# A graph layer with its edges sorted in four chunks a direction in place of two

## The chip, the cores and the metric

The kernel runs on one core of a Trainium2 chip. The metric is the time of one execution on the device in microseconds (us), the median of several runs. The engines are TensorE (PE in the profile; PEld is its weight load), VectorE (DVE), ScalarE (ACT), GpSimd (POOL) and SyncE (SP).

## What is computed

One layer over 6250 nodes of 256 features and 100000 edges: layer norm, a gated graph convolution plus a linear attention over all nodes, a residual, then a mixture of 8 experts of which each token takes 2, and a second residual. What the change touches is the convolution's aggregation, cut here to its core:

```python
def _srgnn_conv(x, W, b, src, dst, num_nodes):
    xl = x @ W.T + b
    msgs = xl[src]
    agg = jax.ops.segment_sum(msgs, dst, num_segments=num_nodes)
    cnt = jax.ops.segment_sum(jnp.ones((src.shape[0],), x.dtype), dst, num_segments=num_nodes)
    return agg / jnp.maximum(cnt, 1.0)[:, None]
...
input_in = _srgnn_conv(hidden, W_in, b_in, src, dst, n)
input_out = _srgnn_conv(hidden, W_out, b_out, dst, src, n)
```

It is run twice, once along and once against each edge. Since the linear map commutes with the mean, the kernel sums the raw normalised rows of the neighbours, and a count, and multiplies by the weights afterwards.

## The kernel before

`gps_layer` runs phases one after the other: `normalise` (rows normalised and stored in DRAM as a high and a low part, 514 floats a row, `split_dram`), `weights`, `aggregate`, `update`, `route`, `sort_tokens`, `experts`, `combine`. The change is inside `aggregate` and the sort that it uses.

The 100000 edges lie as 125 partitions of 800. Each direction is cut into `CHUNKS` column ranges of `CC` columns, so there are `NCH = 2 * CHUNKS` chunks. The 6250 nodes are 49 blocks of 128 (`NBLK`). For each chunk the sort puts the edges in order of their target's block:

- **Keys** (`begin`, L1032 to L1047): a dozen operations on [125, CC] tiles split the packed pair of ends into block, row within the block, and the other end.
- **Counts** (`count`, L540 and L659): 56 times (2 rounds of 28), VectorE makes a mask of the edges of one block and TensorE adds it up over the partitions.
- **Bases** (`bases`, 1 round): running sums give each block its first place, and the tables of units and visits; most operations are on one column.
- **Merges** (`merge`, L540, L694 to L696, L608): 56 times (7 rounds of 8), a mask, three matmuls for the place of each edge of the block, and a predicated copy into `pos`.
- **Slots** (`slots`), five operations that split the place into slot and tile.
- **Spread** (`spread`, L629, L636, L711): for each of the CC columns VectorE builds a one-hot of the slot (2 x 128 wide, `to_slot`) and one of the tile (`R.tiles` wide, `to_tile`), and two matmuls add them into two PSUM banks. In the first chunk ScalarE builds every fourth tile one-hot (L980, L984).
- **Fold** (`fold`, L791 to L806): the two banks are turned and compacted into `other`, the row numbers to gather, and `minus`, the row within the target block; then `decoded` is raised.

A *unit* is two tiles of 128 sorted edges. GpSimd gathers a unit with two indirect DMAs of 128 rows (L967) into a ring of four buffers (`RING = 4`); it may issue unit n when SyncE has counted unit n - 4 as free. A *visit* is one pair of a unit and a block that has edges in it: ScalarE makes the one-hot of the target rows (L993, L997), TensorE multiplies it with the unit's rows by four matmuls of 258 and 256 columns (L1127, L1129), VectorE adds the result into `acc` (L1075). The number of visits is fixed at `VISITS`, the units plus 48 and rounded up.

The order is written out by hand in `beside`: the visits of chunk ch go four to a round, and the steps of the sort of chunk ch + 1 stand between them in the same loop on TensorE and VectorE: 2 rounds of counts, 1 of bases, 7 of merges, CC / 8 of spread; rounds that are left over behind the fold hold visits alone. The first chunk is sorted with nothing beside it, and the last chunk's visits run with no sort. The constants that follow from `CHUNKS`:

| | before | after |
|---|---|---|
| chunks (`NCH`) | 4 | 8 |
| columns of a chunk (`CC`) | 400 | 200 |
| units of a chunk (`UNITS`) | 196 | 100 |
| visits of a chunk (`VISITS`) | 244 | 148 |
| width of the tile one-hot (`ETILES`) | 488 | 296 |
| rounds of a chunk (`ROUNDS`) | 61 | 37 |
| rounds of spread | 50 | 25 |

Of the kernel before, what the change touches and what calls it, by code (L numbers as in the profile page):

```python
# [21 lines left out]
I32 = mybir.dt.int32  # L22
U16 = mybir.dt.uint16
ALU = mybir.AluOpType
# [24 lines left out]

CHUNKS = 2  # L50
CC = EC // CHUNKS
UNITS = whole(-(-EP * CC // (UNIT * P)), RING)
VISITS = whole(UNITS + NBLK - 1, RING)
# [669 lines left out]
class DenseDVE(SortDVE):  # L723
# [31 lines left out]
    def column_starts(self, ch, table, table_base, visits, last):  # L755
# [12 lines left out]
        c.after(dve, nc.vector.tensor_scalar(table, at, float(R.bins - 1), float(table_base), ALU.min, ALU.add))  # L768
        c.after(dve, nc.vector.scalar_tensor_tensor(out=R.row[0:1, 0:VISITS], in0=at, scalar=-1.0,
                                                    in1=T.ramp16[0:1, 0:VISITS], op0=ALU.mult, op1=ALU.add))  # L770
        c.after(dve, nc.vector.tensor_scalar(visits, R.row[0:1, 0:VISITS], float(ch * UNITS + 1), None, ALU.add))
        c.after(dve, nc.vector.scalar_tensor_tensor(out=R.row[0:1, 0:UNITS], in0=R.pa[0:1, 0:UNITS], scalar=1.0,
# [129 lines left out]
def aggregate(nc, A, T, acc, s):  # L902
# [5 lines left out]
    with ctx:  # L908
# [14 lines left out]
        one = sb("g_one", [P, 1])  # L923
        ps = ctx.enter_context(nc.psum_tensor("gps", [P, 2, 512], F32))
        block = ctx.enter_context(nc.Block())
        off_ok, landed, free = s("g_off"), s("g_landed"), s("g_free")
# [5 lines left out]
        def _(sp):  # L932
            dst, src = (a.rearrange("(p c) -> p c", p=EP) for a in (A.dst, A.src))
            sp.dma_start(ends[0:EP, :], dst).then_inc(ends_in, 16)
            for t, h in ((R.slot_i, 0), (R.tile_i, 1)):
                sp.dma_start(t[0:EP, :], src[:, h * CC:(h + 1) * CC]).then_inc(ends_in, 16)

            def one_round(ch, i, start):
# [4 lines left out]
                for q in range(RING):  # L943
                    sp.wait_ge(got[q], (i * RING + start) * (UNIT * 16 // RING) + UNIT * 16)
                    sp.sem_inc(landed, 1)  # L945
                    sp.wait_ge(pe_done, last[q] & 1023)
                    sp.sem_inc(free, 1)
# [60 lines left out]
        def _(dve):  # L1008
            c = Count(chain)
# [5 lines left out]
            class Steps:  # L1015
# [3 lines left out]
                def begin(ch):  # L1019


                    if not ch:
                        dve.wait_ge(ends_in, 48)
                        for t, h in ((R.slot_i, 0), (R.tile_i, 1)):
                            both = ends[0:EP, h * CC:(h + 1) * CC]
# [71 lines left out]
        def _(pe):  # L1097
# [15 lines left out]
            def totals(ch):  # L1113
                def total(n, q, g):
# [6 lines left out]
                    pe.wait_ge(hot_ok, n + 1)  # L1121
                    pe.wait_ge(landed, v[0] & 1023)
                    pe.wait_ge(added, n + 1)
# [768 lines left out]
```

## Time and profile before

| | |
|---|---|
| median of 3 runs | 3833.1 us (3828.0 to 3835.6) |
| the profiled execution | 3826.0 us, span 3824.2 us |
| mean granted TensorE clock | 0.866 of 2.4 GHz |
| aggregation in the span | 183.3 to 2716.4 us |

The rows further down come from the profiled execution. Times in them are microseconds from the start of the span. The granted clock of TensorE has two levels, 1.2 GHz (0.50) and 2.4 GHz (1.00); a value between is a mixture of both over the stretch. Where a line names what ended an idle time, "issue" is time in which the engine waited for nothing that the profile shows.

### The profile page before, as it was taken

How to read it: one execution, taken by the hardware profiler on the slowest of the kernel's cores; microseconds unless marked ns; L12 is line 12 of the kernel's file. 1: busy time of each engine (PE TensorE's matmuls, PEld its weight loads, DVE VectorE, ACT ScalarE, POOL GpSimd, SP SyncE). 2: the span in 40 equal slices, each digit the busy share in tenths (PEclk: the TensorE clock that was granted, in tenths of full speed). 3: DMA queues.
4: the chain of work that ended last, by engine and by line, in shares of the span. 5: the costliest groups of instructions: out<-in, count | busy, mean ns of one | idle time of the engine just before them, and what ended most of it. 6: DMA issues, size and time to landing. Idle time of an engine off the chain costs nothing. (4 is left out here: it accounts for less than half of the span.)

```text
span 3824.2 us, 80496 instructions
## 1 busy us (share of the span) xinstructions
PE 2884.8 (75%) x14287; PEld 1842.0 (48%) x14288; DVE 2470.2 (65%) x6553; ACT 1746.8 (46%) x4026; POOL 1937.3 (51%) x1852
## 2 busy tenths in 40 slices
PE   3568987777767777767777756666799999369985
PEld 3322124444434444434444444444577777269984
DVE  5379997888877888878888832222355554754442
ACT  1004544555544555544555555555322222236663
POOL 1010015677765777755777777777200000348884
PEclk9769999999989999989999955555799997579997
DMA  6100015677765777755777777777311112324445
GB/s 211 41 1 0 0 39 149 184 202 201 201 165 145 199 201 201 200 157 158 202 202 201 202 196 210 209 209 209 113 55 55 55 55 68 115 43 74 75 72 111
DMA packets 197975, 514.83 MB, mean 135 GB/s; under 512 B 34133, under 2 KB 77859, under 8 KB 197280
## 3 DMA queue, kind: packets, MB, share of 16 engines
q0 software_dynamic: 148192, 446.07, 44.4%
q1 hardware_dynamic: 49440, 64.95, 5.3%
q10 hardware_dynamic: 288, 3.20, 0.3%
q8 instruction: 20, 0.33, 0.0%
q14 instruction: 35, 0.29, 0.0%
HBM read 473.63 MB, written 46.82 MB: 136 GB/s over the span
## 5 line engine op out<-in xcount | busy, mean ns | idle before, releaser
L967 POOL DMA_INDIRECT rows<-split_rows,other x1568 | 1545.1, 985 | 961.1 <-issue 407.2
L1127 PE MATMUL gps<-rows,hot 128*128 x1952 | 727.2, 385 | 527.8 <-SPq L945 253.6
L993 ACT ACTIVATE apart<-ramp,minus 128x128 f32<-128x128 f32 x1952 | 676.9, 394 | 964.8 <-PE gps L1129 953.5
L1127 PEld LDWEIGHTS gps<-rows,hot 128*128 128x128 f32 x1952 | 435.0, 223 | 922.0 <-issue 921.6
L711 PE MATMUL e_pp<-e_to_tile,e_to_slot 125*128 125x488 f16 x3200 | 844.3, 377 | 25.0 <-DVE e_to_tile L636 11.0
L1075 DVE TENSOR_TENSOR acc<-acc,gps 128x258 f32 x976 | 413.2, 423 | 607.7 <-PE gps L1129 579.0
L629 DVE SCALAR_TENSOR_TENSOR e_to_slot<-ramp,e_colsum,e_parts 125x256 f16<-125x256 f16 x1600 | 751.9, 474 | 2.4 <-DVE e_before L619 1.9
L1129 PE MATMUL gps<-rows,hot 128*128 x1952 | 611.7, 326 | 0.0
L636 DVE TENSOR_SCALAR e_to_tile<-ramp,e_before 125x488 f16<-125x488 f16 x1500 | 536.9, 358 | 0.0
L997 ACT ACTIVATE hot<-apart,g_one 128x256 fp32r<-128x256 f32 x976 | 496.0, 508 | 31.7
L1129 PEld LDWEIGHTS gps<-rows,hot 128*128 128x128 f32 x1952 | 447.6, 229 | 0.7
L711 PEld LDWEIGHTS e_pp<-e_to_tile,e_to_slot 125*128 125x128 f16 x3200 | 214.9, 99 | 390.5 <-DVE e_to_tile L636 245.1
L1531 POOL IOTA token<- 128x98 int32 x1 | 0.2, 206 | 566.4 <-POOLq L1341 566.4
L1655 POOL DMA_INDIRECT x_rows<-y,xhome x112 | 200.8, 1793 | 64.3 <-issue 36.4
L1320 PE MATMUL upo<-whi,thi 128*128 128x512 f32 (+1 forms) x588 | 225.8, 384 | 0.0
L1322 PE MATMUL upo<-whi,tlo 128*128 128x512 f32 (+1 forms) x588 | 209.6, 356 | 0.0
L1321 PE MATMUL upo<-wlo,thi 128*128 128x512 f32 (+1 forms) x588 | 208.5, 355 | 0.0
L1206 ACT ACTIVATE rz<-upo 128x512 f32<-128x512 f32 x49 | 29.3, 598 | 306.6 <-PE upo L1322 306.6
L608 DVE COPY_PREDICATED e_pos<-e_mask,e_pp 125x400 f32<-125x400 uint16 x224 | 135.7, 606 | 51.4 <-PE e_pp L696 40.8
L1641 POOL DMA_INDIRECT xrows<-x_rows,xidx x112 | 115.0, 1027 | 96.7 <-ACT xidx L1664 62.9
L540 DVE TENSOR_SCALAR e_mask<-e_key,ramp 125x400 f16<-125x400 f16 x452 | 137.6, 325 | 23.7 <-PE e_pa L659 17.9
L1723 DVE TENSOR_TENSOR y<-epy,b 128x256 f32<-128x256 f32 x112 | 42.2, 418 | 157.8 <-DMA x_rows<-y,xhome 157.1
(336 smaller groups left out, 4204.6 us busy)
## 6 DMA issues: line engine op xcount, KB each, us to landing
rows<-split_rows,other POOLq DMA_INDIRECT x1568
split_rows<-both SPq DMA_DIRECT2D x49, 257.0 KB, 3.2
uparts<-split_rows SPq DMA_DIRECT2D x49, 257.0 KB, 2.7
raw<-in_w_dram SPq DMA_DIRECT2D x16, 512.0 KB, 4.3
x_rows<-ux SPq DMA_DIRECT2D x49, 128.0 KB, 1.7
x_rows<-x SPq DMA_DIRECT2D x49, 128.0 KB, 1.7
ux<-in_x_dram SPq DMA_DIRECT2D x48, 128.0 KB, 2.5
X<-in_x_dram SPq DMA_DIRECT2D x6, 896.0 KB, 10.4
```

The costliest lines, as they stand in the source:

```text
L629: last = nc.vector.scalar_tensor_tensor(out=R.to_slot[0:m, k, j, :, :], in0=T.ramp16[0:m, 0:P].unsqueeze(1).to_broadcast([m, 2, P]), scala ...
L636: last = nc.vector.tensor_scalar(R.to_tile[0:m, k, j, :], T.ramp16[0:m, 0:R.tiles], R.col[0:m, e], None, ALU.is_equal)
L711: last = self.nc.tensor.matmul(R.pp[q][:, 0:R.tiles], R.to_slot[0:m, k, j, q, :], R.to_tile[0:m, k, j, :], start=False, stop=False)
L967: nc.gpsimd.indirect_dma_start(out=rows[:, at:at + SPLIT].bitcast(F32), out_offset=None, in_=A.split_dram[:, :], in_offset=bass.IndirectOf ...
L993: last = nc.scalar.activation(apart[:, q % 2, g, :], T.ramp32[:, :], ACT.Square, bias=minus[:, ch % 2, bass.ds(t, 1)])
L997: nc.scalar.activation(hot[:, q % 2, :, :], apart[:, q % 2, :, :], ACT.Relu, bias=one[:, :], scale=-1.0).then_inc(hot_ok, 1)
L1075: nc.vector.tensor_tensor(a, a, ps[:, q % 2, 0:ACOLS], ALU.add).then_inc(added, 1)
L1127: nc.tensor.matmul(ps[:, q % 2, 0:ACOLS], w, rows[:, bass.ds(at + g * SPLIT, ACOLS)], start=g == 0, stop=False)
L1129: last = nc.tensor.matmul(ps[:, q % 2, 0:D], w, rows[:, bass.ds(at + (g * SPLIT + ACOLS), D)], start=False, stop=g == UNIT - 1)
L1320: nc.tensor.matmul(out, thi[:, k, q, :], part(W.hi, o, q), start=False, stop=False)
L1321: nc.tensor.matmul(out, thi[:, k, q, :], part(W.lo, o, q), start=False, stop=False)
L1322: last = nc.tensor.matmul(out, tlo[:, k, q, :], part(W.hi, o, q), start=False, stop=q == p1 - 1)
```

## The change

`CHUNKS` goes from 2 to 4, and every constant of the table follows. The rest makes room for that: more source columns are loaded in four pieces, into four tiles of the sort that are free at that time; the clamp of the visit table moves, since there are now more visits behind the last unit; two waits on running counters mask with 2047 in place of 1023.

```diff
-CHUNKS = 2
+CHUNKS = 4
 CC = EC // CHUNKS
 UNITS = whole(-(-EP * CC // (UNIT * P)), RING)
 VISITS = whole(UNITS + NBLK - 1, RING)
...
-        c.after(dve, nc.vector.scalar_tensor_tensor(out=R.row[0:1, 0:VISITS], in0=at, scalar=-1.0,
-                                                    in1=T.ramp16[0:1, 0:VISITS], op0=ALU.mult, op1=ALU.add))
-        c.after(dve, nc.vector.tensor_scalar(visits, R.row[0:1, 0:VISITS], float(ch * UNITS + 1), None, ALU.add))
+        c.after(dve, nc.vector.scalar_tensor_tensor(out=R.row[0:1, 0:VISITS], in0=at, scalar=float(R.bins - 1),
+                                                    in1=T.ramp16[0:1, 0:VISITS], op0=ALU.min, op1=ALU.subtract))
+        c.after(dve, nc.vector.tensor_scalar(visits, R.row[0:1, 0:VISITS], -1.0, float(ch * UNITS + 1), ALU.mult, ALU.add))
...
+        parts_in = [R.slot_i[:, :], R.tile_i[:, :], R.colsum[:, :].bitcast(I32), R.before[:, :].bitcast(I32)]
+        assert len(parts_in) == CHUNKS
...
-            for t, h in ((R.slot_i, 0), (R.tile_i, 1)):
+            for h, t in enumerate(parts_in):
                 sp.dma_start(t[0:EP, :], src[:, h * CC:(h + 1) * CC]).then_inc(ends_in, 16)
...
-                    sp.wait_ge(pe_done, last[q] & 1023)
+                    sp.wait_ge(pe_done, last[q] & 2047)
...
-                        dve.wait_ge(ends_in, 48)
-                        for t, h in ((R.slot_i, 0), (R.tile_i, 1)):
+                        dve.wait_ge(ends_in, 16 + 16 * CHUNKS)
+                        for h, t in enumerate(parts_in):
...
-                    pe.wait_ge(landed, v[0] & 1023)
+                    pe.wait_ge(landed, v[0] & 2047)
```

## Rows read from the trace of the kernel before

**Rows 1.** Page, first part: busy us, share of the span, number of instructions.

```profile
PE 2884.8 (75%) x14287; PEld 1842.0 (48%) x14288; DVE 2470.2 (65%) x6553; ACT 1746.8 (46%) x4026; POOL 1937.3 (51%) x1852
```

**Rows 2.** Windows: start, last stage, tail; busy time and instructions, clock, DMA share, GB/s.

```profile
183.30:553.60 370.30, 299.67 (x1054) 76.61 (x1054) 333.19 (x934) 140.32 (x200) 21.43 (x2) 0.89 0.01 2
...
1669.80:2222.60 552.80, 424.14 (x2028) 230.87 (x2028) 455.15 (x1272) 293.00 (x732) 388.24 (x392) 0.95 0.68 186
2222.60:2716.40 493.80, 297.75 (x976) 226.40 (x976) 103.81 (x245) 291.93 (x729) 370.12 (x389) 0.50 0.75 208
```

**Rows 3.** Windows, first stage: keys, counts, bases, merges, slots, spread, fold and after.

```profile
553.60:558.10 4.50, 0.00 (x0) 0.00 (x0) 4.09 (x12) 2.29 (x6) 3.29 (x4) 0.50 0.42 111
558.10:583.70 25.60, 20.64 (x89) 10.61 (x89) 17.94 (x64) 9.04 (x23) 16.63 (x18) 0.86 0.66 180
583.70:597.30 13.60, 6.41 (x26) 4.29 (x26) 10.70 (x37) 5.38 (x14) 6.04 (x7) 0.70 0.41 115
597.30:674.20 76.90, 59.51 (x279) 36.32 (x279) 59.31 (x140) 33.64 (x84) 42.63 (x46) 0.99 0.57 154
674.20:676.30 2.10, 0.23 (x2) 0.00 (x0) 1.68 (x4) 0.00 (x0) 0.81 (x1) 1.00 0.67 168
676.30:1095.80 419.50, 326.49 (x1602) 170.32 (x1602) 357.92 (x1001) 239.88 (x600) 318.40 (x318) 1.00 0.72 199
1095.80:1110.70 14.90, 7.84 (x33) 5.22 (x33) 8.00 (x18) 4.40 (x12) 5.93 (x7) 0.68 0.39 108
```

**Rows 4.** Waits, 690 to 1090, then 597.3 to 674: us, times, longest.

```profile
POOL rows L967 <- SPq L947: 11.0, 36, 0.3
...
POOL rows L967 <- SPq L947: 26.9, 21, 3.3
```

**Rows 5.** Lines L636, L540, L608, edges and tokens: ns min/median/max, first and last start.

```profile
L636 DVE TENSOR_SCALAR e_to_tile<-ramp,e_before x1500: 327/340/567, 308.5 to 2206.3; 125x488 f16<-125x488 f16 x188
L636 DVE TENSOR_SCALAR x_to_tile<-ramp,x_before x98: 245/246/247, 3322.8 to 3376.6; 128x112 f16<-128x112 f16 x98
...
L540 DVE TENSOR_SCALAR e_mask<-e_key,ramp x452: 296/318/546, 210.3 to 1787.4; 125x400 f16<-125x400 f16 x151
...
L540 DVE TENSOR_SCALAR x_mask<-x_key,ramp x17: 240/252/2360, 3278.5 to 3319.7; 128x98 f16<-128x98 f16 x17
...
L608 DVE COPY_PREDICATED e_pos<-e_mask,e_pp x224: 599/605/620, 249.1 to 1788.0; 125x400 f32<-125x400 uint16 x112
L608 DVE COPY_PREDICATED x_pos<-x_mask,x_pp x8: 252/257/268, 3305.7 to 3320.4; 128x98 f32<-128x98 uint16 x8
```

**Rows 6.** Windows of the start: counts, merges, spread.

```profile
210.30:238.50 28.20, 26.89 (x57) 5.98 (x57) 17.87 (x57) 0.00 (x0) 0.00 (x0) 0.50 0.00 1
...
249.00:305.60 56.60, 42.40 (x165) 21.02 (x165) 45.81 (x112) 0.00 (x0) 0.00 (x0) 0.92 0.00 0
308.00:544.00 236.00, 222.02 (x799) 46.31 (x800) 235.39 (x700) 140.32 (x200) 0.00 (x0) 0.99 0.00 0
```

**Rows 7.** Timeline, merges, TensorE: start, us, idle before and its releaser.

```profile
622.65 0.38 PE L1127 MATMUL gps<-rows,hot 128*128 x1 [0.50 <-issue]
...
623.35 0.38 PE L694 MATMUL e_pp<-e_tile,ident 128*125 128x400 f16 x1
```

**Rows 8.** Line L1075, the add of a visit.

```profile
L1075 DVE TENSOR_TENSOR acc<-acc,gps x976: 407/424/427, 563.9 to 2716.0; 128x258 f32 x196
```

**Rows 9.** Timeline, TensorE, in the spread of the second stage.

```profile
1283.65 0.38 PE L1127 MATMUL gps<-rows,hot 128*128 x1 [1.33 <-SPq L945]
...
1284.25 1.00 PE L711 MATMUL e_pp<-e_to_tile,e_to_slot 125*128 125x488 f16 x4
1285.78 0.58 PE L1127 MATMUL gps<-rows,hot 128*128 x1 [0.53 <-ACT hot L997]
...
1286.80 1.85 PE L711 MATMUL e_pp<-e_to_tile,e_to_slot 125*128 125x488 f16 x4
1288.31 0.58 PE L1127 MATMUL gps<-rows,hot 128*128 x1
```

## The prediction, made before the change was run

> **What bounds the kernel now.** I read the page first, then `aggregate`'s share of the span by stages, then one stage by phases, then single instructions where two engines hand over.
>
> The page's first part [rows 1] puts TensorE at 75% busy, VectorE at 65% and GpSimd at 51%: a mean over unlike stages. Cut at the first instruction of each chunk's sort, the windows [rows 2, 3] split the aggregation into a start (chunk 0 is sorted, nothing is gathered, 370.3 us), three stages in which chunk ch+1 is sorted beside the visits of chunk ch (553.6 to 1110.7, to 1669.8, to 2222.6: 557.1, 559.1 and 552.8 us), and a tail with the last chunk's visits alone (493.8 us). It ends at 2716.4 us; the 1107.8 us behind it don't depend on the number of chunks.
>
> The tail shows the gather by itself: 389 gathers of 128 rows in 493.8 us, 1.27 us each, one after the other on GpSimd (370.1 us of it work, 0.95 each, the rest issue). The phases of the first stage [rows 3] show where the gather is the bound and where not. In the 50 rounds of one-hots ("spread") 318 gathers take 419.5 us, 1.32 us each: the gather's own pace, a little slowed, and in 400 us of it GpSimd waits for a free buffer for 11.0 us only [rows 4]. TensorE is 78% busy there and still not what sets the pace. The other 137.6 us of the stage (keys, counts, bases, merges, fold and what follows) carry 78 gathers, 1.76 us each: the sort's own chains set that pace, and GpSimd waits for buffers (26.9 us in the merges alone, [rows 4]). So a stage is a stretch at the gather's pace plus a sort whose fixed part the gather does not fill.
>
> **The change part by part.** From the constants: a chunk has 100 units (196), 148 visits (244), 37 rounds (61), 25 spread rounds (50), but still 2 count rounds, 1 of bases and 7 of merges, and now 2 rounds behind the fold (1). There are 8 chunks (4): a start, seven stages, a tail. In all 1600 gathers (1568), 1184 visits (976), 448 counts and 448 merges (224 each), each 200 wide (400); the 1600 tile one-hots are 296 wide (488).
>
> What width is worth I take from the later sort of tokens, which has 98 and 112 columns [rows 5]. A tile one-hot is 0.340 us at 488 and 0.246 at 112: 0.25 ns a column, so 296 costs 0.29, 0.05 less. A mask goes from 0.318 (400) to 0.252 (98): 0.27 at 200. The predicated copy goes from 0.605 to 0.257: 0.37 at 200. An integer operation of the key loses 0.1 us of 0.37.
>
> *Start.* Phases in [rows 6]. Spread: 236 us for 400 edge columns is 0.59 each; three in four build their one-hot on VectorE, so 0.59 - 0.75 x 0.05 = 0.55, x 200 = 110: 126 us less. Merges: 56.6 us for 56; copy and mask lose 0.28 of 1.01 us and a hand-over remains: 0.76 x 56 = 42.6, 14.0 less. Counts: 0.50 us each at a granted clock of 0.50, with TensorE issuing all the time; I take 26.5 for 28.2, 1.7 less. Bases 1.2, keys 1.2, the five operations of `slots` 0.6, fold 2.5 less. Sum 147.2: the start takes 223.1 us and ends at 406.4 (183.3 + 223.1).
>
> *One stage*, by the phases of [rows 3]:
> keys 4.5 to 3.3, twelve operations that lose 0.1 each. Bases 13.6 to 12.4: most of it is on one column, which no width changes. Slots 2.1 to 1.6.
> Counts 25.6 to 25.5: eight visits with seven counts each. The cycle runs from the add to the visit's matmuls (0.6 us), to the counts, to three masks, to the next add; a narrower matmul and mask give 0.25 of 2.9 us back, and against it stands the clock, below. Bounds: 22.5 and 29.
> Merges: 28 visits in 76.9 us, 2.74 each. Of it, on TensorE, 0.70 is the visit (622.65 to 623.35) and 0.50 is idle ahead of it on "issue" [rows 7]; neither depends on the width. The remaining 1.5, two merges and their hand-overs, is what shrinks, and on VectorE two copies and masks by 0.56. With the clock at 2.4 GHz I get 2.3 per visit; at 1.2 GHz a matmul of 200 costs what one of 400 costs now, and the visit's four cost 0.43 more: 2.7. I take 2.5: 70.0. Bounds: 60 and 77.
> Spread: 25 rounds of 4 visits. Three paces compete. The gather: 100 units for 148 visits are 1.35 gathers a visit, x 1.30 = 1.76 us. VectorE: in the start a column costs 0.59 with one tile one-hot in four built elsewhere, so 0.65 to 0.68 with all four, and an add is 0.42 [rows 8]: 1.72 to 1.78 a visit now, less 0.10 for two narrower one-hots: 1.65. TensorE at 1.2 GHz: in the stretch of [rows 9] visits stand 2.53 apart (1285.78 to 1288.31), with a group of four one-hot matmuls at 1.85 against 1.00 before; less 4 x 192 columns at 1.2 GHz (0.64), that is 1.89. Before, the gather needed 1.61 x 1.30 = 2.09 of 2.10 us and left 0.35 of slack to the next pace; now the slack is 0.1 at one clock and negative at the other. I take 1.86: 186 us. Bounds: 176 (gather alone) and 200 (all at the lower clock, with waits).
> Fold and what follows 14.9 to 18.4: the start's fold takes 9.6 us (544.0 to 553.6, [rows 2, 6]), so here some 9.0 are the fold, which loses 2.5, and 5.9 are the four visits behind it, with the buffers full. Now there are eight; the next four go near the gather's pace, 6.0.
> Sum: 3.3 + 25.5 + 12.4 + 70.0 + 1.6 + 186 + 18.4 = 317.2 us, for 100 units, where 557 served 196.
>
> *The clock.* It was at 1.2 GHz (0.50) through all the counts of the start and at 0.92 in its merges [rows 6]. In the stages it falls from 2.4 to 1.2 after the engine has waited for rows: [rows 9], 1.33 us idle at 1283.65, then 0.58 for a matmul of 0.38. The fold does it too: 0.68 in the last phase, 0.86 in the counts behind it [rows 3]. There will be seven folds for three, and each count, merge and one-hot gives TensorE less to do between waits. This is why I don't take the 2.4 GHz value anywhere.
> The Trainium skill ("TensorE: Matmul & The Clock Gate", "What's actually happening") says that the default state is throttled and that activity releases it; by that rule lighter matmuls work against their own speed, and the sum would lean to its 1.2 GHz ends and to rival C. The trace's falls after idle time agree with the rule.
> The same page ("Back-to-back issue gap") has the gap between matmuls go with the number of columns. By that alone a merge would give back 3 x 83 ns on TensorE and the merges would take 62.8 us, 50 us less over seven stages: an estimate from the page. The 0.5 us on "issue" in [rows 7] is time such a rule does not see.
>
> *Tail.* 200 gathers, some 8 of them already out during the rounds behind the last fold: 192 x 1.27 = 244, with the last visits 246 us, for 493.8.
>
> *Costed at nothing:* the clamp moved from one row operation into the other (same count of operations; VectorE, inside the bases); the source indices in four transfers instead of two (they land while GpSimd clears the accumulator, which holds VectorE until 205 us anyway; uncovered, under 1 us); masks of 2047 for 1023.
>
> **Sum.** 406.4 + 7 x 317.2 - 3.3 (no keys in the last stage) + 246 = 2869.5, against 2716.4: +153 us. On the profiled execution's 3826.0 us (span 3824.2) that is 3979; the median of the three runs, 3833.1, is 0.2% above it, so I say 3980. In words: start and tail give 395 us back; seven stages take 2217 us in place of 1669, 548 us more, since a stage's fixed part stays near 131 us and is paid seven times for three.
> The break-even is a stage of 295.3 us.
>
> **Rivals.**
> A, *the clock holds and the gather keeps the pace.* Counts 22.5, merges 2.2 x 28 = 61.6, spread 176, end 17.4, the rest as above: 294.8 a stage, 3823 us, no change. For it: the clock is at 1.00 and 0.99 in spread and merges now. Against it: its falls, and a slack of only 0.1 us.
> B, *faster: counts and merges go with their width.* If these rounds were bound by columns rather than by instructions and hand-overs they would halve (51 us less, 7 already counted in the merges): a stage of 273, 3670 us. It decides once these rounds lose 29 of their 102 us (7.0 are counted, 21.9 are missing). For it: VectorE is busy 59.3 of 76.9 us there. Against it: a mask of 98 columns still costs 0.25 of 0.32, and the idle 0.5 us ahead of each visit.
> C, *TensorE becomes the bound.* At 1.2 GHz nearly throughout: counts 29, merges 77, spread 200, end 19, the rest as above: 342 a stage, 4153 us. For it: the tail is at 0.50 all along [rows 2] with four matmuls a visit. Against it: the mean clock of the first spread is 1.00 [rows 3], so it comes back there whenever it has fallen.
>
> **Numbers.** The forecast, a stage of 305 to 331 us (3890 to 4080), 0.65; A (3795 to 3860) 0.15; B 0.07; C 0.13. A measurement tells about 0.2% from no change. Below that: B and a third of A, faster 0.13; the same 0.04; slower 0.83. The range leaves out B, a part of A and about half of C: 3820 to 4110.
>
> **What would show it.** Seven stages near 317 us and fold after fold at that distance; the start's last fold near 406; tail near 246. In a stage: spread near 186 with GpSimd waiting for buffers more than now, merges near 70, counts unchanged, the granted clock below 0.95 in spread. Wrong if merges take under 55 us, if spread runs at 1.76 a visit with the clock at 1.00 (A), or if the clock stays at 0.50 through it (C).

## The result, and the profile after

The changed kernel is slower: 4146.98 us (median of 4 runs, 4145.28 to 4150.25) against 3832.07 us, a ratio of 1.082 (95% interval 1.080 to 1.084). The prediction said slower, at 3980 us and at most 4110. The profiled execution took 4147.1 us (span 4145.0) for 3826.0: 321 us more, where the sum said 153.

The page's first part, to be held against [rows 1]:

```profile
PE 3015.2 (73%) x16131; PEld 2178.0 (53%) x16132; DVE 2643.4 (64%) x7727; ACT 1910.1 (46%) x4550; POOL 1945.4 (47%) x1884
```

Of the busy shares only that of TensorE's weight loads has risen (53% for 48%), and no engine is near its limit. The windows (span, then busy time of each engine with its instructions, granted clock, DMA share, GB/s) tell more: start, the first stages, the last one, tail, as in [rows 2].

```profile
183.30:418.10 234.80, 149.22 (x654) 56.65 (x654) 187.98 (x591) 54.15 (x100) 21.32 (x2) 0.73 0.01 4
418.10:756.50 338.40, 244.89 (x1245) 167.20 (x1245) 248.66 (x777) 179.22 (x449) 197.61 (x205) 0.78 0.59 158
756.50:1093.20 336.70, 242.92 (x1245) 166.17 (x1245) 247.03 (x778) 177.81 (x446) 194.23 (x200) 0.78 0.58 156
...
2433.50:2766.30 332.80, 232.91 (x1244) 157.16 (x1244) 246.59 (x777) 178.16 (x446) 194.45 (x201) 0.84 0.58 159
2766.30:3033.20 266.90, 180.65 (x592) 137.34 (x592) 62.72 (x148) 176.01 (x440) 186.58 (x196) 0.50 0.70 194
```

The seven stages take 332.8 to 339.2 us, 335.5 in the mean (predicted 317.2). One by its phases (keys, counts, bases, merges, slots, spread, fold, visits behind the fold), to be held against [rows 3]:

```profile
756.50:759.90 3.40, 0.00 (x0) 0.00 (x0) 2.99 (x13) 0.85 (x3) 2.75 (x3) 0.50 0.80 209
759.90:786.20 26.30, 20.89 (x89) 13.83 (x89) 14.14 (x64) 9.03 (x23) 11.03 (x12) 0.50 0.46 123
786.20:797.70 11.50, 6.40 (x26) 4.71 (x26) 8.71 (x36) 4.91 (x14) 4.29 (x5) 0.50 0.38 105
797.70:874.00 76.30, 63.00 (x277) 50.77 (x277) 44.67 (x139) 33.79 (x85) 36.44 (x39) 0.54 0.48 129
874.00:876.00 2.00, 0.68 (x2) 0.13 (x2) 1.39 (x5) 0.32 (x1) 1.16 (x2) 0.50 0.68 199
876.00:1072.10 196.10, 139.71 (x802) 87.29 (x802) 166.73 (x500) 119.44 (x299) 129.01 (x132) 0.97 0.65 177
1072.10:1078.60 6.50, 3.02 (x19) 2.62 (x20) 4.65 (x13) 0.71 (x2) 1.91 (x2) 0.56 0.51 152
1078.60:1093.20 14.60, 9.22 (x32) 6.83 (x30) 3.75 (x10) 8.76 (x23) 7.64 (x8) 0.50 0.48 112
```

Two things stand out. The granted clock in counts and merges is 0.50 and 0.54 (over the seven stages 0.50, and 0.52 to 0.74), for 0.86 and 0.99 before, and the merges take 76.3 us with matmuls half as wide, for 76.9. And the spread, at nearly full clock, takes 1.96 us a visit (196.1 / 100), while the gather in it has room: 132 gathers in 196.1 us, 1.49 us each, for 1.32 in [rows 3]. The waits of that spread (us, times, longest) say the same:

```profile
PEld gps L1129 <- issue: 85.6, 97, 1.1
ACT apart L995 <- PE gps L1131: 75.1, 99, 4.9
POOL rows L969 <- SPq L949: 36.0, 29, 3.9
...
PE gps L1129 <- DVE acc L1077: 32.0, 62, 0.7
...
DVE acc L1077 <- PE gps L1131: 25.0, 62, 0.9
PEld e_pp L711 <- DVE e_to_tile L636: 14.8, 43, 2.6
```

GpSimd now waits 36.0 us in 196 for a free buffer, for 11.0 us in 400 in [rows 4]. Ahead of nearly every visit (97 times) the weight load of its first matmul stood 0.88 us on "issue", with nothing to wait for that the profile shows. On TensorE's timeline two visits stand 1.69 and then 2.07 us apart:

```profile
902.21 0.38 PE L1129 MATMUL gps<-rows,hot 128*128 x1 [0.66 <-ACT hot L999]
...
902.80 0.68 PE L711 MATMUL e_pp<-e_to_tile,e_to_slot 125*128 125x296 f16 x4
903.90 0.38 PE L1129 MATMUL gps<-rows,hot 128*128 x1 [0.42 <-DVE acc L1077]
...
904.51 0.80 PE L711 MATMUL e_pp<-e_to_tile,e_to_slot 125*128 125x296 f16 x4
905.97 0.38 PE L1129 MATMUL gps<-rows,hot 128*128 x1 [0.66 <-SPq L947]
```

What stands in that gap is seen in the trace's line for L1119 (ns min/median/max, first and last start; PEldq is TensorE's sequencer): each visit loads the number of its unit from SBUF into a register.

```profile
L1119 PEldq TENSOR_LOAD <-visit_unit x1184: 296/302/502, 422.6 to 3028.6; - x198
```

In the 100 visits of that spread the time from the start of this load to the visit's first weight load is 0.94 us at least and 0.99 in the mean: nearly all of it is the load and the register operations behind it (wait values, addresses), one after the other. The first weight loads of two visits stand 1.70 us apart at least and 1.95 in the mean. So TensorE's own stream of instructions is 1.70 us of a visit, and waits add 0.25.

### The profile page after: what moved, and what is told of

Read it like the earlier page. It is cut to its first block and busy times, and to the rows that moved or that the text cites. A ratio compares the mean times of both kernels' runs of the same rounds, so it can differ in the third digit from the quotient of the medians.

```text
span 4145.0 us, 92188 instructions
## 1 busy us (share of the span) xinstructions
PE 3015.2 (73%) x16131; PEld 2178.0 (53%) x16132; DVE 2643.4 (64%) x7727; ACT 1910.1 (46%) x4550; POOL 1945.4 (47%) x1884
## 5 line engine op out<-in xcount | busy, mean ns | idle before, releaser
L1129 PE MATMUL gps<-rows,hot 128*128 x2368 | 926.9, 402 | 649.4 <-DVE acc L1077 299.2
L995 ACT ACTIVATE apart<-ramp,minus 128x128 f32<-128x128 f32 x2368 | 821.0, 394 | 1158.3 <-PE gps L1131 1149.8
L1129 PEld LDWEIGHTS gps<-rows,hot 128*128 128x128 f32 x2368 | 559.5, 236 | 1000.3 <-issue 997.9
L1077 DVE TENSOR_TENSOR acc<-acc,gps 128x258 f32 x1184 | 501.6, 424 | 563.7 <-PE gps L1131 445.7
L1131 PE MATMUL gps<-rows,hot 128*128 x2368 | 782.1, 341 | 0.0
L711 PE MATMUL e_pp<-e_to_tile,e_to_slot 125*128 125x296 f16 x3200 | 625.5, 301 | 43.8 <-DVE e_to_tile L636 35.0
L999 ACT ACTIVATE hot<-apart,g_one 128x256 fp32r<-128x256 f32 x1184 | 601.6, 508 | 38.4
L1131 PEld LDWEIGHTS gps<-rows,hot 128*128 128x128 f32 x2368 | 581.7, 246 | 0.0
L636 DVE TENSOR_SCALAR e_to_tile<-ramp,e_before 125x296 f16<-125x296 f16 x1550 | 497.6, 321 | 0.0
L540 DVE TENSOR_SCALAR e_mask<-e_key,ramp 125x200 f16<-125x200 f16 x904 | 229.8, 282 | 84.8 <-PE e_pa L659 70.8
L608 DVE COPY_PREDICATED e_pos<-e_mask,e_pp 125x200 f32<-125x200 uint16 x448 | 170.2, 380 | 154.2 <-PE e_pp L696 131.9
L694 PE MATMUL e_pp<-e_tile,ident 128*125 128x200 f16 x448 | 166.5, 372 | 24.1 <-DVE e_mask L540 19.5
L1208 ACT ACTIVATE rz<-upo 128x512 f32<-128x512 f32 x49 | 29.3, 597 | 306.0 <-PE upo L1324 306.0
```

The costliest lines, as they stand in the source:

```text
L540: return self.nc.vector.tensor_scalar(R.mask[0:n, k, :], R.key[0:n, :], self.T.ramp32[0:n, bass.ds(b, 1)], None, ALU.is_equal).then_inc(R. ...
L636: last = nc.vector.tensor_scalar(R.to_tile[0:m, k, j, :], T.ramp16[0:m, 0:R.tiles], R.col[0:m, e], None, ALU.is_equal)
L711: last = self.nc.tensor.matmul(R.pp[q][:, 0:R.tiles], R.to_slot[0:m, k, j, q, :], R.to_tile[0:m, k, j, :], start=False, stop=False)
L995: last = nc.scalar.activation(apart[:, q % 2, g, :], T.ramp32[:, :], ACT.Square, bias=minus[:, ch % 2, bass.ds(t, 1)])
L999: nc.scalar.activation(hot[:, q % 2, :, :], apart[:, q % 2, :, :], ACT.Relu, bias=one[:, :], scale=-1.0).then_inc(hot_ok, 1)
L1077: nc.vector.tensor_tensor(a, a, ps[:, q % 2, 0:ACOLS], ALU.add).then_inc(added, 1)
```

## The experiments

Eighteen kernels ran. The phases below are read as in [rows 3], from the first instruction of each phase on VectorE's timeline of the profiled execution, in us: the mean of the seven stages (three with two chunks), "behind the fold" of those followed by a stage, and the tail from the end of the last fold to the last add (so it holds the visits behind that fold too). "Spread" holds the 2 us of slots. The time is the median of the runs. Beside a_qbest and b_qbest the kernel before took 3825.1 us, beside the others 3831.3 to 3833.8, so these two are to be read by their ratios.

| kernel | time | counts | merges | spread | behind fold | tail |
|---|---|---|---|---|---|---|
| four chunks (the change) | 4147.0 | 26.3 | 75.4 | 197.3 | 15.0 | 281.6 |
| a_wide: tile one-hots 488 | 4186.0 | 26.3 | 75.3 | 201.2 | 14.8 | 281.6 |
| a_half: half the gathers | 4088.0 | 26.2 | 74.0 | 192.9 | 14.1 | 272.7 |
| a_fill: zeros in merges | 4122.8 | 26.3 | 72.4 | 197.4 | 14.8 | 281.7 |
| a_sp: SyncE's order | 4121.3 | 26.3 | 75.0 | 195.5 | 14.9 | 266.6 |
| a_lag: later add | 4088.1 | 26.3 | 76.2 | 188.4 | 14.7 | 280.8 |
| a_dbl: load twice | 4476.7 | 29.3 | 82.2 | 229.2 | 15.5 | 314.6 |
| a_early: load earlier | 4022.9 | 22.1 | 70.3 | 188.6 | 14.8 | 281.5 |
| a_q: one load for four | 3978.9 | 22.5 | 70.0 | 182.5 | 14.7 | 278.9 |
| a_qbest | 3919.0 | 22.3 | 68.6 | 178.5 | 14.1 | 265.7 |
| two chunks (before) | 3832.1 | 25.0 | 76.4 | 421.2 | 6.4 | 499.2 |
| b_half: half the gathers | 3693.4 | 24.8 | 74.1 | 394.9 | 6.8 | 443.2 |
| b_qbest | 3792.5 | 22.0 | 71.8 | 419.9 | 4.8 | 499.3 |

**Is the gather the pace?** Only the first tile of each unit is gathered, and the visit's matmuls use its rows twice; the sums are not the reference's.

```diff
-                for g in range(UNIT):
+                for g in range(1):
...
-                    sp.wait_ge(got[q], (i * RING + start) * (UNIT * 16 // RING) + UNIT * 16)
+                    sp.wait_ge(got[q], (i * RING + start) * (16 // RING) + 16)
...
-                        nc.tensor.matmul(ps[:, q % 2, 0:ACOLS], w, rows[:, bass.ds(at + g * SPLIT, ACOLS)],
+                        nc.tensor.matmul(ps[:, q % 2, 0:ACOLS], w, rows[:, bass.ds(at, ACOLS)],
```

> The kernel after the change with half of its gathers: of each unit of two tiles only the first is gathered, and the visit's matmuls use those rows twice (the sums are not the reference's; everything else runs as it did). Theory 1 (TensorE, VectorE and the number of visits set the pace, not the gather): the stages stay within 8 us of 335, the tail falls from 267 us at most to 250 (148 visits at 1.7 us), and the time stays between 4060 and 4150. Rival (the gather's pace, 1.35 gathers a visit at 1.3 to 1.4 us, or its contention sets the spread): spread falls from 195 to 175 us or less, the time below 4010.

> The kernel before with half of its gathers in the same way (the sums are not the reference's). Theory 1: there the gather covered the loop between TensorE and VectorE only just. Without it the 200 visits of a spread go at the loop's pace, some 2.0 us with tiles 488 wide, 400 us for 420; the tail goes at 1.7 us for each of 244 visits, 415 us for 494; the time goes from 3833 to 3690 to 3730. Rival (the prediction's own step: 0.35 us of slack below the gather to VectorE's floor of 1.75 us a visit): spread 350 us, three times 70 us less, the time near 3550.

Measured: 4088.0 us (ratio to the kernel before 1.067, 1.065 to 1.069) and 3693.4 us (0.964, 0.962 to 0.966). GpSimd's waits in a_half from 900 to 1060 us:

```profile
POOL rows L969 <- SPq L949: 102.3, 55, 3.0
```

In a_half GpSimd stands idle for 102.3 of 160 us and the spread loses 4.4 of 197.3. In b_half the spread falls by 26.3 us to 1.96 a visit ((394.9 - 2.1) / 200), the same as in the kernel after (1.95), and not to the 1.75 that the prediction gave VectorE. So a visit costs 1.91 to 1.96 us in a spread without the gather (1.91 in a_half, one-hots 296 wide; 1.96 in b_half, 488 wide), and the gather lay just above that pace in the kernel before and lies below it in the kernel after. The tail shows it too: with half the gathers a visit takes 1.79 us (443.2 / 248, with the four behind the fold), at a clock of 0.50, where I had expected 1.7.

**The width.** The spread's tile one-hots and their matmuls are 488 wide again, four chunks stay.

```diff
-            last = nc.vector.tensor_scalar(R.to_tile[0:m, k, j, :], T.ramp16[0:m, 0:R.tiles], R.col[0:m, e],
+            last = nc.vector.tensor_scalar(R.to_tile[0:m, k, j, :], T.ramp16[0:m, 0:R.wide], R.col[0:m, e],
...
-                last = self.nc.tensor.matmul(R.pp[q][:, 0:R.tiles], R.to_slot[0:m, k, j, q, :],
+                last = self.nc.tensor.matmul(R.pp[q][:, 0:R.wide], R.to_slot[0:m, k, j, q, :],
```

> The kernel after the change, but with tile one-hots of 488 columns again in the spread (one-hot and its two matmuls; the further columns hold zeros and nothing reads them): four chunks alone, without the narrowing. By the prediction's prices a one-hot costs 0.05 us more on VectorE and four matmuls 0.32 us more on TensorE at 2.4 GHz. If VectorE's work is the pace, a stage's spread goes from 195 to 205 us and the start's from 111 to 118: 4147 goes to about 4225. If the loop over two visits is, with one one-hot and one pair of matmuls of it on the path, about +0.1 to +0.25 us per two visits: 200 to 207 a stage, 4190 to 4240. If the gather is the pace, spread stays at 195 and only the start changes: 4155.

Measured: 4186.0 us, 39 more. The start's spread takes 8.4 us more (121.6 for 113.2), a stage's 3.9. The narrowing is worth 39 us of the change, and less than half in a stage of what VectorE's busy time (2 x 0.05 us a visit, 10 us) would give: VectorE is not the pace there.

**The clock.** Three matmuls of zeros, 200 wide, into a part of the PSUM bank that nothing reads, ahead of the three of each merge.

```diff
+        for _ in range(3):
+            nc.tensor.matmul(R.pp[k % 2][0:n, R.cols:2 * R.cols], T.zeros16[:, 0:n], R.tile16[:, :], start=True, stop=True)
```

> The kernel after the change, with three further matmuls of 200 columns of zeros into an unused part of the same PSUM bank ahead of the three of each merge: TensorE has the columns of the kernel before in the merges and no more waits. Theory (the granted clock, 0.54 in the merges, costs what the narrower matmuls should give): the clock rises above 0.8 in the merges and they fall from 76 us to 66 to 71 a stage and from 50 to 43 in the start; the time goes to 4090 to 4120. Rival (instructions and hand-overs set the merges, whatever the clock): the merges stay within 3 us of 76 if the added matmuls lie in idle time, or rise by up to 14 us (56 x 0.25) if they lie on the path; the time is 4130 to 4250.

Measured: 4122.8 us (1.075, 1.073 to 1.077), 24 less than without them. The windows of the start's merges and of the first stage's, with 330 and 442 matmuls for 165 and 277:

```profile
247.70:294.90 47.20, 39.30 (x330) 31.15 (x330) 31.47 (x111) 0.00 (x0) 0.00 (x0) 0.95 0.00 0
456.60:529.40 72.80, 55.39 (x442) 46.78 (x442) 43.93 (x139) 33.45 (x85) 36.04 (x38) 0.98 0.50 135
```

More work on TensorE made the merges shorter: the clock goes from 0.50 in the start and 0.52 to 0.74 in the stages to 0.95 and to 0.98 or 0.99, and the merges lose 2.8 us in the start and 3.0 in a stage. So the lighter matmuls had cost the clock. How much of the miss against 64 us (2.3 x 28) that is, this run does not settle, since the zeros stand on the path themselves. The same merge of the start in the kernel after, then in a_fill (start, us; idle time before and what ended it):

```profile
270.62 0.42 PE L694 MATMUL e_pp<-e_tile,ident 128*125 128x200 f16 x1 [0.49 <-DVE e_mask L540]
271.53 0.38 DVE L608 COPY_PREDICATED e_pos<-e_mask,e_pp 125x200 f32<-125x200 uint16 x1 [0.53 <-PE e_pp L696]
```

```profile
270.63 0.47 PE L695 MATMUL e_pp<-e_tile,zeros 128*125 128x200 f16 x3 [0.28 <-DVE e_mask L540]
270.94 0.25 PE L696 MATMUL e_pp<-e_tile,ident 128*125 128x200 f16 x1
271.51 0.38 DVE L608 COPY_PREDICATED e_pos<-e_mask,e_pp 125x200 f32<-125x200 uint16 x1 [0.40 <-PE e_pp L698]
```

From the first real matmul to the copy it takes 0.57 us at the higher clock for 0.91 at the lower, but the zeros ahead take 0.31 of that back. So 3.0 us is what is left of the clock's price. If one merge in two pays for its zeros, as here, another 28 x 0.31 = 8.7 us belong to the clock. That makes an estimate of 11 to 12 us in all, the whole of the miss; no run shows it. The Trainium skill ("TensorE: Matmul & The Clock Gate", "What's actually happening") has the throttled clock as the default that activity releases; the rise to 0.98 by added matmuls agrees.

**SyncE's order.** `landed` of unit u+1 is raised before the wait for the last visit of unit u.

```diff
                 for q in range(RING):
-                    sp.wait_ge(got[q], (i * RING + start) * (UNIT * 16 // RING) + UNIT * 16)
-                    sp.sem_inc(landed, 1)
+                    if q < RING - 1 or not final:
+                        p = (q + 1) % RING
+                        sp.wait_ge(got[p], (i * RING + start + (RING if p == 0 else 0)) * (UNIT * 16 // RING) + UNIT * 16)
+                        sp.sem_inc(landed, 1)
                     sp.wait_ge(pe_done, last[q] & 2047)
```

> The kernel after the change, with SyncE's order of hand-over changed: `landed` of unit u+1 is raised before SyncE waits for the last visit of unit u, where it was raised behind that wait. Theory (where visits are alone, in the tail and in the eight visits behind a fold, a round trip TensorE to SyncE to TensorE stands in each new unit): the tail falls from 267 us to between 246 and 252, the gather's own 1.27 us each, the eight visits from 14.7 to 12 us, and the rest of a stage hardly changes; the time goes from 4147 to 4095 to 4115. If the same round trip is also part of the loop in the spread, spread falls by over 8 us a stage and the time below 4060. Rival (the lower clock alone makes the tail longer): tail within 3 us of 267, time within 10 us of 4147.

Measured: 4121.3 us, 26 less. The tail falls from 281.6 to 266.6, at the near end of what was expected, and with it 2 us a stage in the spread; the visits behind a fold stay at 14.9, which was expected otherwise. Waits of the tail in the kernel after (2780 to 3033 us):

```profile
PE gps L1129 <- SPq L947: 59.9, 88, 2.0
```

and in a_sp from 2750 to 3002 us, where those for SyncE fall to a third:

```profile
PE gps L1134 <- issue: 30.5, 85, 0.6
PE gps L1134 <- DVE acc L1082: 21.1, 31, 0.9
PE gps L1134 <- SPq L949: 19.0, 31, 2.1
```

**A loop or a stream?** My first theory for the spread's 1.95 us was a loop over two visits: matmuls, add, two one-hots, the one-hots' matmuls, the next visit but one. Its rival was TensorE's own stream, in which the load of the unit number stands. Three edits tell them apart. The load, with the two register operations on its value, ahead of the sort's step:

```diff
                 for g in range(UNIT):
+                    if not g and hasattr(unit, "ahead"):
+                        unit.ahead(i * RING + q, q)
                     step(u, q, g)
```

> The kernel after the change, with one thing moved: TensorE's load of the visit's unit number (the register load at the head of `total`) is issued ahead of the sort's step that stands before the visit, not behind it. Theory 1 (in the spread a loop between TensorE and VectorE of 3.8 us for two visits sets the pace, and one such load of 0.30 us lies on it): the first full stage's spread falls from 196 us to about 181 (0.15 us a visit, 100 visits), seven stages give 105 us, counts and merges another 20 to 60; the time goes from 4147 to between 3980 and 4040. Rival (the gather, 1.36 us each, or contention on the DMA queues sets the pace of the spread): spread stays within 3 us of 196 and the time above 4120. Rival (the granted clock of counts and merges is the whole of the loss): spread unchanged, merges unchanged.

The add of visit n-2, with four PSUM buffers, in the step of visit n:

```diff
-                    if not g and behind(n, ch * VISITS + 1):
-                        add(n - 1, (q - 1) % RING)
+                    if not g and behind(n, ch * VISITS + 2):
+                        add(n - 2, (q - 2) % RING)
```

> The kernel after the change, with VectorE's add one visit later: four PSUM buffers for the visits' sums in place of two, and in the step of visit n the add of visit n-2, where it was that of n-1. Theory (a loop over two visits, visit to add to one-hots to the matmuls ahead of the next visit but one, sets the spread): the loop now runs over more visits and the next limit shows, TensorE's own issue at 1.7 us a visit, VectorE's work at 1.7 or the gather at 1.77: spread falls from 195 us to 176 to 182; counts and merges, which have the same loop, fall by 2 to 5 us together; the time goes from 4147 to 3990 to 4040. Rival (TensorE's sequencer alone sets the pace, with the load and the register operations of each visit one after the other): spread stays within 4 us of 195 and the time above 4110.

The load issued twice:

```diff
+                    _, u = nc.values_load_multi_w_load_instructions(
+                        visit_unit[0:1, ch % 2, bass.ds(n - ch * VISITS, 1)], engines=(mybir.EngineType.PE,),
...
-                    pe.wait_ge(landed, v[0] & 2047)
+                    pe.wait_ge(landed, u[0] & 2047)
```

> The kernel after the change, with the load of a visit's unit number issued twice, one behind the other, at its old place (one copy is used for the wait, one for the address). Another 0.30 us in TensorE's instruction stream of each visit. Theory (loop over two visits, with one load on it, and the same in counts and merges): the reverse of the kernel with the early load, spread +9 to +15 us a stage, counts and merges +9 together: 7 x 21 = 147, the time 4270 to 4300. If every visit pays the load in full (TensorE's sequencer sets the pace): spread +30 us a stage, 7 x 40 = 280, 4420. If the load lies beside other work: 4147 to 4170.

Measured: 4022.9 (124 less), 4088.1 (59 less), 4476.7 (330 more, ratio 1.168, 1.166 to 1.170). A third-stage spread in a_lag and in a_dbl:

```profile
1189.00:1378.00 189.00, 134.58 (x805) 87.15 (x804) 167.87 (x509) 121.22 (x303) 129.99 (x134) 0.98 0.68 186
```

```profile
1295.90:1524.00 228.10, 156.50 (x804) 101.79 (x802) 167.06 (x508) 119.90 (x300) 130.93 (x134) 0.85 0.57 153
```

The loop theory did not hold as I had it. Widening the loop gave 8.9 us a stage in the spread, half of what it had to, and nothing in counts and merges; and the second load cost 0.32 us a visit in the spread ((229.2 - 197.3) / 100), all of its 0.30 and a little for the clock, which fell to 0.85, not the half that a loop over two visits would charge. Over all, 330 us are 0.28 for each of 1184 visits, and 0.21 for each of the 156 from the last fold on. Moving the load is worth 4.2 us in the eight visits of the counts, 5.1 in the merges, 8.7 in the spread, and nothing in the tail. Not all of the 4.2 is the load: the clock in the counts rose as well, from 0.50 to 0.80 in four of the seven stages and to less in two, and in the one stage where it stayed at 0.50 they fell to 23.3.

The distances between visits in the traces say what limits. In the spread of the second stage they are (us, shortest and mean) 1.70 and 1.95 in the kernel after, 1.69 and 1.87 in a_early, 1.69 and 1.86 in a_lag, 2.07 and 2.26 in a_dbl. The median falls from 2.05 to 1.73 in a_early and 1.72 in a_lag: either edit takes away waits, and then most visits stand at the stream's own 1.70; the second load lengthens the stream itself. So the pace of 1.95 is the stream, 1.70, and waits of the loop on top of it, 0.25. The loop is part of it, the stream is the larger part.

**One load for four visits.** The sequencer can fill four registers with one load at the head of a round. On TensorE:

```diff
+                def ahead(n):
+                    _, regs[:] = nc.values_load_multi_w_load_instructions(
+                        visit_unit[0:1, ch % 2, bass.ds(n - ch * VISITS, RING)], engines=(mybir.EngineType.PE,),
```

> The kernel after the change, with TensorE's load of the visits' unit numbers for four visits at once, one load a round in place of four. The doubled load cost 330 us, 0.28 for each of 1184 visits, as if every visit paid it in full: so TensorE's instruction stream (load, register operations, matmuls) sets the pace of the stages and the tail, not the loop with VectorE. If so, taking three of four loads out gives 0.21 us a visit wherever no other limit is near: the spread falls from 195 us to the gather's pace or VectorE's, 175 to 182, counts by 2, merges by 6, the tail by 15 to 25; 7 x 23 + 20 = 180 and the time 3940 to 3990. If the load is as hidden as the early load left it (124 us for the move): 4010 to 4030.

and in the same way also VectorE's load of the add's target block:

> As the one before, and VectorE's load of the target block of each add also for four visits at once. If VectorE's stream is the limit behind TensorE's (it is busy 168 of the 196 us of a spread, and its load and register operations are not counted as busy): the spread falls by another 5 to 12 us a stage, 35 to 80 us in all. If the gather is: under 15 us.

Measured: 3978.9 us (168 less than the kernel after; ratio to before 1.038, 1.037 to 1.040) and 4115.8 us (137 more than that). The first did what the stream theory asks in the stages, with 182.5 us for spread and slots and 1.25 us for the shortest distance of two visits, but not in the tail, which gave back 2.7 us where 15 to 25 were expected; with SyncE's order as well (a_qbest) the tail is 265.7 us, hardly less than with that order alone. A spread of a_q:

```profile
1148.60:1327.70 179.10, 144.98 (x804) 83.19 (x802) 164.18 (x506) 120.01 (x301) 133.08 (x134) 0.98 0.72 195
```

VectorE is busy 164.2 of 179.1 us, and the gathers stand 1.35 us apart (179.1 / 133): both are now near. The second failed, against every theory that I had written down. The trace's lines for VectorE's load, in a_q and then in a_qd:

```profile
L1074 DVEq TENSOR_LOAD <-table x1184: 298/305/557, 424.6 to 2857.0; - x198
```

```profile
L1076 DVEq TENSOR_LOAD <-table x304: 315/965/1002, 421.6 to 2995.6; - x152
```

A load of four values behind VectorE's one-hots takes 965 ns in the median, at the head of a round, for 305 where a single value is loaded ahead of the add. VectorE's timeline in a_qd shows the hole, once a round:

```profile
1200.82 0.48 DVE L629 SCALAR_TENSOR_TENSOR e_to_slot<-ramp,e_colsum,e_parts 125x256 f16<-125x256 f16 x1 [1.14 <-PE e_pp L711]
...
1208.64 0.48 DVE L629 SCALAR_TENSOR_TENSOR e_to_slot<-ramp,e_colsum,e_parts 125x256 f16<-125x256 f16 x1 [1.12 <-PE e_pp L711]
```

and TensorE's waits for the one-hots behind it, where the clock falls as well (0.90 from 1190 to 1392 us): the spread grows by 20.4 us a stage. Why the load is that slow there was not taken apart. On TensorE a load of four values takes 0.33 us. The Trainium skill ("DMA: Bandwidth & Descriptors", "Latency and other measured facts") puts such a load at some 600 ns at least and has it amortised over four. The measured 302 ns for one value are half of that and decide here; four at once paid on TensorE and not on VectorE.

**Together.** The kernel after with two, then with four of the edits, and the loads of both engines:

> The kernel after the change with both edits, the load ahead of the sort's step and `landed` raised ahead of the wait for the last visit. If the two are independent: 4147 - 124 - 26 = 3997 us, within 10. If the hand-over of SyncE stands next behind the load in the spread: below 3975.

> The kernel after the change with all four edits: early load, SyncE's order, zeros in the merges, later add. Both former gains are in the kernel with two of them, 3992 us; the zeros gave 24 us by themselves. Theory of the loop: 3992 - 24 and the spread from 185 to 177, the gather's pace, seven times: 3900 to 3920. If the sequencer's stream sets the pace: 3965. In either case slower than the kernel before (3831), as seven stages still pay some 120 us each outside the spread.

> The kernel after the change with both loads four at a time, SyncE's order and the zeros in the merges. The earlier runs give 26 us for SyncE's order and 24 for the zeros. If these add to the loads: 50 us below the run with both loads, 3870 to 3920. It is above the kernel before as long as a stage takes more than 295 us.

> Four chunks with what helped: TensorE's load for four visits at once, SyncE's order, zeros in the merges, the later add; VectorE's loads as they were. From 3979: 26 for SyncE's order, 24 for the zeros, at most 20 for the later add: 3910 to 3930. It stays above the kernel before, as a stage of about 300 us is still longer than 295.

Measured: 3992.0, 3980.3, 4077.6 and 3919.0 us. The first edits add up (4147 - 124 - 26 = 3997). The later add gives next to nothing in the spread once the load is early (184.7 for 185.2), and the 12 us between a_both and a_all stand mostly in the merges (1.1 us a stage, 2.8 in the start), so the zeros gave about half of what they gave alone. Both theories had expected a_all lower, at 3900 to 3920 or at 3965. a_qall had been expected at 3870 to 3920; it has the load for four on VectorE, which had just proved slow. With the best set the ratio to the kernel before is 1.024 (1.023 to 1.026) and a stage is 306 us, 10 above the break-even of 295.3 that the prediction worked out (some 293 with the start and the tail that it really has).

The same with two chunks:

> The kernel before with both edits. In its counts and merges, where the sort's chains set the pace, the load of 0.30 us a visit is worth what it was in the kernel after (4 us in the counts and 5 in the merges of a stage): three stages give 27 us. In its spread and tail the gather sets the pace and nothing changes. The time goes from 3833 to between 3795 and 3815. If the spread of before was also held by the loop, it falls by 10 us a stage more: 3775.

> The kernel before with early load, SyncE's order and the later add. The gather covers the loop there, so the later add gives something in the counts and merges of three stages only, 2 to 5 us each: from 3813 to 3797 to 3812. If the gather of before is also delayed by late visits (a buffer is free later), the spread falls from 420 to 412 and the time to 3785.

> The kernel before (two chunks) with both loads four at a time and SyncE's order. Outside the spread its chains hold the visits' loads as well: counts 25 to 21, merges 76 to 70 in three stages, 30 us; its spread and tail are at the gather's pace, of which 420 can fall to 411 (1.29 us a gather) and no further. 3780 to 3800; below the 3801 of the best kernel so far by up to 20 us.

> Two chunks with TensorE's load for four visits at once, SyncE's order and the later add. The spread and the tail are at the gather's pace, so against the kernel with the early load in its place (3801) only counts and merges can gain, and they gained the same from either form of the load in the kernel after: 3790 to 3805, 0.8 to 1.1% below the kernel before.

Measured: 3813.0, 3800.8, 3811.8 and 3792.5 us. b_all and b_qbest, with ratios of 0.9916 (0.990 to 0.993) and 0.9923 (0.990 to 0.994) to the kernel before, can't be told apart; they are the fastest of those that compute everything. In b_qbest it comes mostly from counts and merges (3.0 and 4.6 us a stage); its spread stays at the gather's pace. b_qall missed its 3780 to 3800.

## Why the prediction was right in sign and too small

*Sign.* The argument held: a stage's fixed part does not shrink with its edges. Without its spread a stage takes 138 us now and took 135, and it is paid seven times for three.

*Start.* Predicted 223.1 us, measured 234.8. Spread 111.2 (110) was right. 2.8 us are a later begin of the keys, which in the other kernels of four chunks with the same start lay anywhere between 205.3 and 208.4 us. 1.4 are the counts (27.9 for 26.5). The merges, 50.1 at a clock of 0.50, had been put at 42.6 by a price read at 0.92: with the clock restored (a_fill) they take 47.3, so at least 2.8 of the 7.5 are the clock; how the rest divides between clock and hand-overs that I had scaled with the width is open.

*Stage.* Keys 3.4 (3.3), bases 11.8 (12.4), fold 6.3 (6.5) and the operations' prices (mask 0.27 to 0.28, copy 0.37 to 0.38 us) were right, and counts 26.3 (25.5) nearly. The terms that missed, in 18 us a stage:

- Spread 195 for 186. **This is the step that failed**: "Before, the gather needed ... 2.09 of 2.10 us and left 0.35 of slack to the next pace". The next pace was 1.96 (b_half), so the slack was 0.14. I had looked for it among the engines' busy times, VectorE's 1.65 and TensorE's matmuls, and none of them holds the load of 0.302 us and the register operations that each visit has in TensorE's stream, 1.70 us long with its matmuls. It stood in the trace of before as "issue", as in the 0.50 us of [rows 7], which I had read for the merges and not for the spread. The other pace that I had feared, TensorE at the lower clock (1.89), is not what came: the clock of the spread was 0.94 in the first stage and 0.96 to 0.99 in the others, where I had put it below 0.95. The change takes the visits of a unit from 1.24 to 1.48: at 1.96 us each that is 2.44 us a unit, under its two gathers (2.64), and then 2.90, over them.
- Merges 75.4 for 70. The bound of 77 held, the value did not: at least 3.0 us are the clock (a_fill), 5.1 the load's place (a_early), and both together with the rest of a_qbest give 68.6.
- The eight visits behind the fold, 15.0 for 11.9: I had let four of them run at the gather's pace, 1.5 us; the eight take some 1.9 each, at a clock of 0.50, and half the gathers change that by 0.9 us in all.

*Tail.* Predicted 246, measured 266.9: not the gather's 1.27 us each but 1.80 for each of 148 visits. 15 us of it are SyncE's order (a_sp); a_half without that edit takes 8.9 off. With 1.35 gathers to a visit the tail had ceased to be the gather's, by the same count as in the spread.

*Rivals.* C gave 4153 us, near the measured 4147, and that was in good part luck: its stages were too long (342 us for 335.5) where its start and tail, the forecast's, were too short by 33 us together. Its clock near 1.2 GHz held in counts, bases and behind the fold and in part in the merges, but in the spread the clock was 0.94 to 0.99 and TensorE's share in the limit was its stream, not its columns. A fell by the stream, B by the counts and merges, which together did not shrink (101.7 us a stage for 101.4).

Not settled: what the 0.15 us between VectorE's busy time and the pace in a_q is (VectorE's own load of 0.305 us a visit is not in its busy time), how much of the merges is the clock, and what sets the tail once SyncE's order is changed. The load alone out of the stream altogether was not tried.

## What to carry to other kernels

Before you trade fewer bytes or columns for more iterations, find the pace of one iteration when its bound is taken away: run the kernel with half its transfers, as b_half does. Two paces 7% apart change places easily. Read "issue" in front of a matmul as work of the sequencer (loads of registers, address arithmetic), which no busy time holds, and count it per iteration. Splitting a sort or any stage with a fixed part pays only while start and tail give back more than the fixed part times the stages added.

## What was unexpected of the hardware

- A load of one value from SBUF into a register takes 302 ns of TensorE's sequencer, and a second one costs the kernel 0.28 us a visit; one load of four takes 330 ns there, and 965 ns in the median on a busy VectorE, for 305 ns of a single one.
- Matmuls of zeros made a stretch faster: the granted clock rose from between 0.52 and 0.74 to 0.98, and the merges fell by 3.0 us a stage with twice the columns.
- Visits alone never got the higher clock: 0.50 in the tails of the kernels before and after, and of a_q and a_half.
